# A fused transformer block on one core: attention scores in 32x64 tiles, PV multiplies in two of four double steps, and one 2048-column block transpose for two steps

## The edit

- Scores: each product over 64 dimensions in 64x128 tiles becomes two accumulating products over 32 dimensions in 32x64 tiles, the tile form of the PV multiply. Both steps of a double step are in flight in different row quarters. `q_set` and `k_set` are laid out for this, with 16 DMAs for each head instead of 4.
- PE order: the PV run of 256 instructions, which was spread over three double steps (40, 104, 112), is now in the last two double steps of each half unit (112, 144); the projection pieces are in the first two.
- A piece takes a whole bank of `o_ps` (512 columns in one matmul for q and k) where it took two halves; the PV run of a half unit then waits until ACT has copied out the pieces (`evicted`).
- One piece of q moves from double step 0 to double step 2, and one piece of k from 8 to 10.
- DVE: both bias-and-minimum operations of a double step, then one transpose of 2048 columns for two steps; it was minimum, transpose, minimum, transpose.
- ACT: a double step takes its exponentials without the lag of one step, alternating with the copies.
- `wout_gated` has one buffer instead of two.

```diff
-EXP_LAG = 1
+SLOTS = 2
...
-PV_STEPS = {2: (1, 0, 5), 4: (1, 5, 18), 6: (1, 18, 32), 10: (0, 0, 5), 12: (0, 5, 18), 14: (0, 18, 32)}
-
-PIECES = ((0, "v", 0, 0), (0, "v", 1, 0), (0, "q", 0, 1), (2, "y", 0, -1), (2, "y", 1, -1),
-          (8, "q", 1, 1), (8, "k", 0, 1), (8, "k", 1, 1), (10, "y", 2, -1), (10, "y", 3, -1))
-FIRST_PIECES = (("q", 0), ("q", 1), ("k", 0), ("k", 1))
-
-EVICT_STEP = {("v", 0): 0, ("v", 1): 1, ("q", 0): 1, ("y", 0): 2, ("y", 1): 2, ("q", 1): 8, ("k", 0): 9, ("k", 1): 9,
-              ("y", 2): 10, ("y", 3): 10}
-O_STEP = {7: 1, 15: 0}
+PV_STEPS = {4: (1, 0, 7), 6: (1, 7, 16), 12: (0, 0, 7), 14: (0, 7, 16)}
+
+PIECES = ((0, "v", 0, 0, 0), (0, "v", 1, 1, 0), (2, "y", 0, 2, -1), (2, "y", 1, 3, -1), (2, "q", 0, 0, 1),
+          (8, "q", 1, 0, 1), (8, "k", 0, 1, 1), (10, "y", 2, 2, -1), (10, "y", 3, 3, -1), (10, "k", 1, 0, 1))
+FIRST_PIECES = (("q", 0, 0), ("q", 1, 1), ("k", 0, 2), ("k", 1, 3))
+
+LAST_PIECES = ((STEPS, "y", 0, 2), (STEPS, "y", 1, 3), (STEPS + 4, "y", 2, 2), (STEPS + 4, "y", 3, 3))
+LAST_PV = STEPS + 2
 INVERT_STEP = {2: 1, 10: 0}
-DRAIN = 12
+DRAIN = 13
...
+def pieces_at(u, s):
+
+
+    listed = [(t, what, i, bank, u + offset) for t, what, i, bank, offset in PIECES
+              if not isinstance(u, int) or 0 <= u + offset < UNITS]
     if isinstance(u, int) and u == UNITS - 1:
-        listed += [(STEPS + t, what, i, 0) for t, what, i, offset in PIECES if what == "y"]
-    return listed
+        listed += [(t, what, i, bank, u) for t, what, i, bank in LAST_PIECES]
+    return [(what, i, bank, n, pieces_before(u) + place + 1)
+            for place, (t, what, i, bank, n) in enumerate(listed) if t == s]
...
+def output_at(u, s):
+
+
+    if s in (0, QT) and not live(u, s - STEPS // 2 - 1):
+        return None
+    return {0: 2 * u - 2, QT: 2 * u - 1, STEPS: 2 * u, LAST_PV + 2: 2 * u + 1}.get(s)
...
+        q_set = [sbuf(f"q_set{a}", [P, 2, HALF]) for a in range(2)]
+        k_set = [sbuf(f"k_set{a}", [P, 2, HALF]) for a in range(2)]
...
+        s_ps = ctx.enter_context(nc.psum_tensor("s_ps", [P, SLOTS, T], F32))
         o_ps = ctx.enter_context(nc.psum_tensor("o_ps", [P, QUADS, 512], F32))
-        regions = [o_ps[:, 2 * r:2 * r + 2, RUN_COLS:2 * RUN_COLS] for r in range(2)]
...
-                        sync.wait_ge(scored, STEPS * n - (QT if a == 0 else 0))
-                    for half in range(2):
-                        sync.dma_start(q_set[a][DH * half:DH * half + DH, :],
-                                       stage[rows, 0, :]).then_inc(qk_placed[a], 16)
-                    for half in range(2):
-                        sync.dma_start(k_set[a][DH * half:DH * half + DH, :],
-                                       stage[rows, 1, half * HALF:(half + 1) * HALF]).then_inc(qk_placed[a], 16)
...
+                        for slot in range(SLOTS):
+                            sync.wait_ge(scored[slot], 4 * (QT * n - (SLOTS * 2 if a == 0 else 0)))
+                    for quad in range(QUADS):
+                        for dims in range(2):
+                            rows = slice(DH * a + QUAD * dims, DH * a + QUAD * dims + QUAD)
+                            own = slice(QUAD * quad, QUAD * quad + QUAD)
+                            tiles = stage[rows, 0, :].rearrange("p (i r k) -> p r i k", r=2, k=P)[:, quad // 2]
+                            sync.dma_start(q_set[a][own, dims, :].rearrange("p (i k) -> p i k", k=P),
+                                           tiles).then_inc(qk_placed[a], 16)
+                            half = quad % 2
+                            sync.dma_start(k_set[a][own, dims, :],
+                                           stage[rows, 1, half * HALF:(half + 1) * HALF]).then_inc(qk_placed[a], 16)
...
+                def exponential(u, s):
+                    g = STEPS * u + s
+                    r = s % SCORE_RING
+                    scale = -1.0
+                    act.wait_ge(biased, summed(u, s))
+                    if s % QT == 0 and live(u, s - STEPS):
+                        act.wait_ge(inverted, 2 * (u - 1) + s // QT + 1)
+                    nc.scalar.activation(scores[:, r, :], scores[:, r, :], ACT.Exp, scale=scale,
+                                         bias=low[:, r:r + 1], accum_out=row_sum[:, s:s + 1]).then_inc(exped, 1)
...
+                def double(u, s):
+                    run = output_at(u, s)
+                    if run is not None:
+                        act.wait_ge(pv_done, 8 * run + 8)
                         nc.scalar.activation(
                             o_t[:, :, :].rearrange("p t (q c) -> p q t c", q=QUADS),
                             o_ps[:, :, 0:RUN_COLS].rearrange("p q (t c) -> p q t c", c=QUAD),
                             ACT.Copy).then_inc(o_t_done, 1)
-                    for place, what, i, n in evictions_at(u, s):
-                        evict(place, what, i, n, regions[region_of(u, place)], pieces_before(u))
-                    for half in range(2):
-                        b = ln2_batch(u, s, LN2_CONSTANTS[half])
-                        if b is not None and b < B - 2:
-                            ln2.constants(act, b, half)
-
-                for k, (what, i) in enumerate(FIRST_PIECES):
-                    evict(k, what, i, 0, regions[k % 2], 0)
+                    listed = pieces_at(u, s)
+                    for place in range(max(len(listed), 2)):
+                        if place < 2 and s < STEPS:
+                            exponential(u, s + place)
+                        if place < len(listed):
+                            evict(*listed[place])
...
+                def smallest(u, s):
+                    g = STEPS * u + s
+                    a, qt, r = s // QT, s % QT, s % SCORE_RING
+                    if s % QT == 0:
+                        dve.wait_ge(strip_ready[a], u // B + 1)
+                    if live(u, s - SCORE_RING):
+                        dve.wait_ge(turned, g - SCORE_RING + 1)
+                    dve.wait_ge(scored[s % SLOTS], 4 * (QT * u + s // 2) + 4)
+                    dve.sem_inc(dve_passed, 1)
+                    first = min((QT - 1 - qt) * P, CORNER)
+                    nc.vector.tensor_tensor_reduce(
+                        out=scores[:, r, :], in0=s_ps[:, s % SLOTS, :], in1=strip[a][:, first:first + T],
+                        scale=-1.0, scalar=BIG, op0=ALU.add, op1=ALU.min,
+                        accum_out=low[:, r:r + 1]).then_inc(biased, 1)
+
+                def turn(u, i):
+                    if not live(u, i) or i >= STEPS:
+                        return
+
+                    dve.wait_ge(exped, STEPS * u + i + 2)
+                    run = (i % STEPS) // QT
+                    if i % QT == 0 and live(u, i - STEPS):
+                        dve.wait_ge(pv_done, 8 * (2 * (u - 1) + run + 1))
+                    nc.vector.transpose(p_turned[:, run, i % QT:i % QT + 2, :].rearrange("p s k -> p (s k)"),
+                                        scores[:, i % SCORE_RING:i % SCORE_RING + 2, :].rearrange("p s k -> p (s k)")
+                                        ).then_inc(turned, 2)
+
                 def slot(u, s):
-                    g = STEPS * u + s
-                    if s < STEPS:
-                        a, qt, r = s // QT, s % QT, s % SCORE_RING
-                        if s % QT == 0:
-                            dve.wait_ge(strip_ready[a], u // B + 1)
-                        if live(u, s - SCORE_RING):
-                            dve.wait_ge(turned, g - SCORE_RING + 1)
-                        dve.wait_ge(scored, g + 1)
-                        dve.sem_inc(dve_passed, 1)
-                        first = min((QT - 1 - qt) * P, CORNER)
-                        nc.vector.tensor_tensor_reduce(
-                            out=scores[:, r, :], in0=s_ps[:, s % 2, :], in1=strip[a][:, first:first + T],
-                            scale=-1.0, scalar=BIG, op0=ALU.add, op1=ALU.min,
-                            accum_out=low[:, r:r + 1]).then_inc(biased, 1)
-                    i = s - T_LAG
-                    if live(u, i) and i < STEPS:
-                        dve.wait_ge(exped, g - T_LAG + 1)
-                        run = (i % STEPS) // QT
-                        if i % QT == 0 and live(u, i - STEPS):
-                            dve.wait_ge(pv_done, 2 * (u - 1) + run + 1)
-                        nc.vector.transpose(p_turned[:, run, i % QT, :],
-                                            scores[:, i % SCORE_RING, :]).then_inc(turned, 1)
+                    if s % 2 == 0:
+                        if s < STEPS:
+                            smallest(u, s)
+                            smallest(u, s + 1)
+                        turn(u, s - T_LAG)
...
-                def score(u, t):
-                    g = STEPS * u + t
-                    a, qt = t // QT, t % QT
-                    if t % QT == 0:
-                        pe.wait_ge(qk_placed[a], 64 * u + 64)
-                    if live(u, t - 2):
```

(162 more changed lines are left out.)

74 lines of the change are left out of this document (21 added, 53 removed).

## The computation

```python
h = layernorm(x) * (1 + ca) + sa
q, k, v = split(h @ w_qkv.T)                       # 4 batches x 16 heads x 1024 x 64
scores = einsum('bhid,bhjd->bhij', q, k) * dh ** -0.5
attn = softmax(scores + bias[j - i])               # 1024 x 1024 for each batch and head
x = x + ga * (einsum('bhij,bhjd->bhid', attn, v) @ w_out.T)
h = layernorm(x) * (1 + cb) + sb
x = x + gb * fp4_linear(silu(fp4_linear(h, w_gate)) * fp4_linear(h, w_up), w_down)
```

## The kernel as it stood

| | |
|---|---|
| median of three runs | 1562.32 us (1559.21 to 1562.79) |
| the profiled execution | 1561.68 us, span 1559.9 us |
| PE busy | 1455.5 us (93%) |
| DVE busy | 1392.4 us (89%) |
| ACT busy | 933.4 us (60%) |
| POOL busy | 516.7 us (33%) |
| mean granted TensorE clock | 0.969 |

### One profiled run, no edit

The page is one execution under the profiler, slowest core; times in us unless marked ns, Lnnn a source line. Parts: engine busy times, 40 slices in busy tenths (PEclk is TensorE's granted clock), DMA queues, the critical chain, the costliest instruction groups (busy, mean ns, idle before and its releaser), DMA issues. The chain is left out here.

```text
span 1559.9 us, 52409 instructions
## 1 busy us (share of the span) xinstructions
PE 1455.5 (93%) x20997; PEld 897.5 (58%) x20997; DVE 1392.4 (89%) x1971; ACT 933.4 (60%) x1555; POOL 516.7 (33%) x490
## 2 busy tenths in 40 slices
PE   6799999999999999999999999999999999874677
PEld 3356656566666565665665656666656565552565
DVE  7599999999999999999999999999999999997996
ACT  4466666666666666666666666666666666652342
POOL 4312232223222322123222322232223322456865
PEclk8799999999999999999999999999999999997897
DMA  6444444444444443444444444444444444410000
GB/s 191 110 102 102 109 118 105 100 106 111 104 108 103 104 104 92 94 109 107 101 104 113 116 101 100 106 114 108 100 98 106 100 96 93 99 29 1 7 20 28
DMA packets 90237, 148.95 MB, mean 95 GB/s; under 512 B 22208, under 2 KB 35712, under 8 KB 90192
## 3 DMA queue, kind: packets, MB, share of 16 engines
q1 hardware_dynamic: 88208, 143.43, 39.0%
q0 software_dynamic: 1840, 4.52, 0.9%
q10 hardware_dynamic: 144, 0.39, 0.1%
HBM read 9.85 MB, written 4.19 MB: 9 GB/s over the span
## 5 line engine op out<-in xcount | busy, mean ns | idle before, releaser
L696 ACT ACTIVATE scores<-scores,low 128x1024 f32<-128x1024 f32 x512 | 587.5, 1148 | 301.0 <-DVE low L729 301.0
L729 DVE CUSTOM_DVE_ANT_0 scores<-s_ps,strip 128x1024 f32<-128x1024 f32 x512 | 619.1, 1209 | 131.3 <-PE s_ps L841 118.0
L739 DVE STREAM_TRANSPOSE p_turned<-scores 128x1024 f32<-128x1024 f32 x512 | 634.9, 1240 | 0.0
L841 PE MATMUL s_ps<-k_set,q_set 64*128 64x512 f32 x2048 | 534.3, 629 | 14.2 <-DVE low L729 7.4
L859 PE MATMUL o_ps<-p_turned,v_set 32*64 32x256 f32 x16384 | 517.6, 380 | 11.5 <-ACT y_out L681 11.5
L859 PEld LDWEIGHTS o_ps<-p_turned,v_set 32*64 32x64 f32 x16384 | 372.0, 132 | 214.1 <-issue 110.8
L604 POOL TENSOR_TENSOR y_out<-y_out,row_inv 128x512 f32<-128x512 f32 x128 | 133.1, 1040 | 725.9 <-ACT y_out L681 725.9
L841 PEld LDWEIGHTS s_ps<-k_set,q_set 64*128 64x128 f32 x2048 | 172.6, 188 | 216.2 <-issue 130.9
L607 POOL TENSOR_TENSOR x_sb<-x_sb,y_out 128x512 f32<-128x512 f32 x128 | 164.5, 1285 | 10.1
L819 PEld LDWEIGHTS o_ps<-wout_gated,o_t 128*128 128x128 f32 x1024 | 119.1, 191 | 50.2 <-issue 47.2
L826 PE MATMUL o_ps<-hT,w_pair 128*128 (+1 forms) x512 | 130.0, 397 | 7.6 <-issue 6.0
(11 more groups left out here) (115 smaller groups left out, 715.5 us busy)
## 6 DMA issues: line engine op xcount, KB each, us to landing
v_set<-v_stage SPq DMA_DIRECT2D x1024, 64.0 KB, 2.0
q_set<-stage SPq DMA_DIRECT2D x128, 256.0 KB, 3.7
h_unit<-hT SPq DMA_DIRECT2D x32, 512.0 KB, 3.3
k_set<-stage SPq DMA_DIRECT2D x128, 128.0 KB, 3.7
x_sb<-x_in SPq DMA_DIRECT2D x4, 512.0 KB, 6.9
corner_up<-bias_t SPq DMA_DIRECT2D x1, 2048.0 KB, 10.1
corners<-corner SPq DMA_DIRECT2D x1, 2048.0 KB, 7.5
strip<-corners POOLq DMA_DIRECT2D x16, 128.0 KB, 2.9
```

What stands on the lines that cost most here:

```text
L696: nc.scalar.activation(scores[:, r, :], scores[:, r, :], ACT.Exp, scale=-1.0, bias=low[:, r:r + 1], accum_out=row_sum[:, i:i + 1]).then_in ...
L729: nc.vector.tensor_tensor_reduce(out=scores[:, r, :], in0=s_ps[:, s % 2, :], in1=strip[a][:, first:first + T], scale=-1.0, scalar=BIG, op0 ...
L739: nc.vector.transpose(p_turned[:, run, i % QT, :], scores[:, i % SCORE_RING, :]).then_inc(turned, 1)
L841: last = nc.tensor.matmul(s_ps[:, t % 2, h * HALF:(h + 1) * HALF], q_set[a][rows, qt * P:(qt + 1) * P], k_set[a][rows, :], start=True, sto ...
```

## On the chip

New time over old: 1.105, so slower.

The changed kernel takes 1726.24 us (median of 4 runs, 1720.42 to 1731.81) beside 1562.47 us before: ratio 1.105, 95% interval 1.101 to 1.110. It is slower by about 164 us, and the forecast of 1585 us (1515 to 1635) missed by 141 us.

The account below looks back on a forecast made before the run. PE and DVE were taken to share the attention's bound by turns; half units of 21.0 us against 20.8 gave +13 us over 64, plus about 10 us for less dense scores or PV: 1585 us, range 1515 to 1635.

Parts of the forecast that it names:

- More and smaller DMAs should stay hidden: DMAs for the changed layouts: the larger number of smaller DMAs was expected to stay hidden; no time was added for them.
- The sum for PE, DVE and ACT: Attention half unit, four double steps: 4.7 + 4.9 + 5.8 + 5.6 = 21.0 us against 20.8; over 64 half units +13 us.
- the prediction's margin of 10 us: Added to the whole kernel: about 10 us for scores or PV running less densely than assumed.
- The first term: Double step with two pieces: PE has 3.8 us, but the loop of scores, two minimums and latencies gives 4.7 us.
- the second: Double step with three pieces: 4.9 us.
- The stall before the first PV share: Third double step: PE waits 1 us for three copies interleaved with two exponentials, making the step 1.8 + 1.0 + 3.0 = 5.8 us.
- The rival case: Matching tiles remove PE's change-over and copies come early: half unit about 20.0 us, kernel 1512 us; faster by over 0.3%: 0.35.
- The idle time that the change was expected to win back: DVE's 131.3 us idle before the minimum; the change can win it back, because scores can run under one long transpose.

## Afterwards

### Why the kernel got slower, and where the forecast failed

**The main cause is the number of DMAs that one queue has to issue.** The change writes q and k of a head with 16 DMAs instead of 4. From one issue to the next SyncE's queue needs about 0.65 us here, and with the 32 DMAs of v and one of h it is held for about 43.0 us by a unit of two heads, where the kernel before took 41.6 us for a whole unit. Of 780 us the queue waited for others during 55 us, before during 251 us.

The unit grew beyond those 43.0 us, to 46.6, since the queue and PE also wait for each other in turn: 3.1 us pass in the queue until PE is done with `v_set`, and then 16 DMAs of v, one of h and 16 of q and k stand ahead of PE's next scores. PE stood still for 3.3 us at the start of each unit, in the steady part of the attention, until the last DMA into `k_set` had landed (122.3 us in all), and in 24 of 31 cases its first double step afterwards took 5.3 to 6.8 us instead of 4.0, with the granted clock at 0.50 for part of it.

Three runs show it. With q and k written by 4 DMAs a head, and everything else of the change in place (as many bytes, but not the rows of q and k that the scores need), the kernel took 1568.1 us: 158 of 164 us were gone. With 16 DMAs a head of 1 KB each instead of 64 KB it took 1688.4 us, so with hardly any bytes moved 120 us of loss remain. The kernel before, with 16 DMAs a head, shorter rows in each, and nothing else changed, took 1773.1 us instead of 1561.4.

**"More and smaller DMAs should stay hidden" was the step that failed.** The prediction dismissed them in one sentence. It gave no figure for how long the issuing queue is taken. The trace of before had what was needed: the queue waited for others during 250.6 of 780 us, which is 13.4 us of each unit of 41.6 us, and 2 issues of q took 1.17 us, 0.6 us each. The change adds 24 issues a unit, 14.4 us at 0.6 us each: no slack is left. The term that the prediction put at nothing measured 158 us.

**The sum for PE, DVE and ACT was right, though partly by compensation.** It gave 4.7 + 4.9 + 5.8 + 5.6 = 21.0 us for the four double steps of a half unit. With 4 DMAs a head they took 4.00, 5.39, 5.96 and 5.60 us, 20.95 together, and the kernel 1568 us, where 64 half units of +0.2 us gave 1575 before the prediction's margin of 10 us. The first term was too large by 0.7 us and the second too small by 0.5 us: in the code a double step's scores wait in two parts, the first half for one minimum and the rest for the next, and the second double step's scores, which started early, were stretched to 2.62 us. That this explains both differences is a reading of the timeline and was not tested.

**The stall before the first PV share was real, at 0.77 us instead of 1 us.** PE waited that long for ACT's third copy of a piece in each half unit. When the late pieces of q and k were moved back to their earlier double steps (with 4 DMAs a head), the wait fell to 0.35 and 0.46 us in the two halves of a unit, and the kernel to 1548.8 us, 0.8% under the kernel before. So one part of the change, the later place of these two pieces, cost some 18 us where the DMAs were few (1.0036 and 0.9923 of the kernel before). With many DMAs the later place of the q piece has a use: in the kernel before with 16 DMAs, where that piece's copy comes first in the unit, ACT waited 84 us in all for DMAs to release the buffer, and the changed kernel does not. Whether the changed kernel with 16 DMAs would lose by the early pieces was not tried.

**The rival case named a gain that seems to be there but is small.** It said that matching tile forms save the change-over on PE, for half units of 20.0 us and a kernel of 1512 us. The traces agree with the saving, at a small size: scores and the PV share that follows are 1.71 us apart, start to start, in the 32x64 form, and were 1.91 us apart (813.72 to 815.63) when the scores were in the 64x128 form; in the kernel with 4 DMAs, 32x64 scores and the 128x128 pieces that follow are 1.89 us apart. The Trainium skill, "TensorEngine Tiling (Array Packing)", section "Key Properties", says that a change of tiling mode drains TensorE; the 0.2 us agree with that, though no run changed the form alone. The long transpose did its part too: one of 2048 columns takes 2.31 us, two of 1024 took 2.48 us. But scores now start after both minimums of a double step and both steps' results come together, so DVE still idles about 1 us before a minimum in two of four double steps, 167.6 us in all with 4 DMAs a head, beside 131.3 us before. With the q and k pieces early as well it idles 148.6 us. The idle time that the change was expected to win back was not won back even without the DMAs.

### What to carry to other kernels

Count the DMAs that one queue issues in a period, multiply by the duration of one issue in the trace, and compare with the period, before asking whether bytes or latency matter. A layout that splits a copy by groups of partitions pays for each piece at the issuing queue, also where all data engines are half idle. When a queue's waits in a profile are small or gone, suspect it of being the bound, although no row of busy time lists it, and look at what its remaining waits are for: here they closed a loop between the queue and PE. The idle time that a full queue causes on PE can also cost clock afterwards. Whether a second issuing engine would have hidden the issues was not tried.

### What the runs showed of the hardware

- A DMA issued by SyncE held its queue for 0.59 us at 1 KB (32 bytes on each of 32 partitions), for 0.59 to 0.64 us at 64 KB (q and k), 0.59 us at 64 KB (v) and 0.54 us at 512 KB (`h_unit`); 0.62 to 0.66 us lie between two issues. It is not the same for every DMA: in the kernel before, two of k with 128 KB each took 2.34 us, 1.2 us each. The Trainium skill, "DMA: Bandwidth & Descriptors", section "Issuing engines are not separate DMA queues", calls the time on the sequencer to initiate a DMA usually small relative to the DMA itself. Here it was a third of the 2.0 us to landing, and as issues do not overlap while landings do, it decided the time.
- The Trainium skill, "Perfetto Trace Analysis", section "What 'DMA-bound' means", says that for a solid sequencer track large descriptors are what matters. Here it was the number of DMAs: with the 512-byte rows of q kept and 4 DMAs instead of 16, 158 of the 164 us of loss were gone, and with 1 KB instead of 64 KB in each of the 16 DMAs only 38 us.
- A transpose of 32x32 blocks took 1.24 us for 1024 columns and 2.31 us for 2048, so two in one save 0.17 us.
- After PE had been idle for 3.28 us, the granted TensorE clock was 0.50 from 897.2 to 899.5 us, and the 32 score instructions took 3.53 us; after an idle time of the same 3.28 us before 942.58 it stayed at 1.00 and they took 2.06 us. So an idle time of this length was followed by the lower level in some units and not in others.
